# Steps of one tile of 128 edges in a three-layer graph attention kernel

### What does this kernel compute?

```python
xp = (x @ W).reshape(-1, H, C)                  # H = 8 heads, C = 32
a_src = einsum('nhc,hc->nh', xp, att_src); a_dst = einsum('nhc,hc->nh', xp, att_dst)
alpha = a_src[src] + a_dst[dst] + edge_attr @ w_e   # the third layer has no edge_attr
alpha = leaky_relu(alpha, 0.2)
m = segment_max(alpha, dst); ex = exp(alpha - m[dst])
denom = segment_sum(ex, dst)
out = segment_sum(xp[src] * (ex / denom[dst])[:, :, None], dst) + bias
# layer 1: relu before and after; layer 2: + x, layernorm; layer 3: + xn @ W_res,
# layernorm, gelu feed-forward of width 1024, layernorm
```

### What was edited?

A step has one tile instead of two: 1616 steps and tiles, 101 sweeps a layer. The table `of` holds four node ranges (or two block numbers) in a word, and a load's word is taken apart by division and remainder in the addresses. The three bf16 parts of `a_dst` are no longer added up by three matmuls of 8 columns a tile but by one of 24 and a VectorE sum over the three; the edge weights get 24 columns a tile too, of which 16 are zero. VectorE's accumulations are spread over more places of a sweep, and the turn of the normalised rows in the last layer comes later in it.

```diff
-J = 2
+J = 1
+W_PACK, W_BASE = 4, WINDOWS + 1
+B_PACK, B_BASE = 2, PAD_BLOCK + 1
...
-    psA = psum[:, 0, 0:G * H]
-    psO = psum[:, 0, P:3 * P]
+    psA = psum[:, 0, 0:3 * G * H].rearrange("p (t q h) -> p t q h", q=3, h=H)
+    psO = psum[:, 2, P:3 * P]
...
+        def unpacked(eng, word, pack, base):
+            _, v = nc.values_load_multi_w_load_instructions(
+                word, engines=[eng], min_val=0, max_val=base ** pack - 1, ...)
+            return [x // base ** r % base for x in v for r in range(pack)]
         def windows_of(eng, M, q):
-            a = M * S + q * (S // 4)
-            _, w = nc.values_load_multi_w_load_instructions(m["of"][0:1, a:a + S // 4], engines=[eng],
-                                                            min_val=0, max_val=WINDOWS)
-            return list(w)
+            at = (M * S + q * (S // 4)) // W_PACK
+            return unpacked(eng, m["of"][0:1, at:at + S // 4 // W_PACK], W_PACK, W_BASE)
...
-                        _, at = nc.values_load_multi_w_load_instructions(
-                            m["of"][32:33, M * S:(M + 1) * S], engines=[ENG.SP], min_val=0, max_val=PAD_BLOCK)
+                        at = unpacked(ENG.SP, m["of"][32:33, M * S // B_PACK:(M + 1) * S // B_PACK], B_PACK, B_BASE)
...
                     for half in range(2):
...
-                            for q in range(3):
-                                last = X.matmul(psA[:, t * H:(t + 1) * H], onehot_t[:, b, t, :],
-                                                a3[:, bass.ds(w[t // J], 1), q, :].rearrange("p o h -> p (o h)"),
...
+                            last = X.matmul(psA[:, t, :, :].rearrange("p q h -> p (q h)"), onehot_t[:, b, t, :],
+                                            a3[:, bass.ds(w[t // J], 1), :, :].rearrange("p o q h -> p (o q h)"),
...
                 def add_sources(M, between=None):
                     k = M % SLOTS
                     dve.wait_ge(pre_ready, M + 1)
+                    n = ch.inc(V.reduce_sum(alpha[:, :].rearrange("p (t h) -> p t h", h=H),
+                                            psA.rearrange("p t q h -> p t h q"), axis=AX.X))
                     dve.wait_ge(gathered[k], 16 * G * (M // SLOTS + 1))
+                    ch.wait(dve, n)
...
                     if more:
                         add_sources(M + 1, lambda: to(1))
+                    to(2)
                     quarter(2)
-                    to(2)
+                    to(3)
                     if more:
-                        tile_maxima(M + 1)
-                    to(3)
+                        tile_maxima(M + 1, lambda: to(4))
+                    to(5)
                     quarter(3)
-                    to(4)
+                    to(6)
                     if more:
-                        carries(M + 1)
+                        carries(M + 1, lambda: to(7))
...
-                    to(5)
+                    to(9)
                     if more:
-                        maxima(M + 1)
-                    to(6)
+                        maxima(M + 1, lambda: to(10), lambda: to(11))
+                    to(12)
...
-                    to(7)
+                    to(13)
                     if more:
-                        differences(M + 1)
+                        differences(M + 1, lambda: to(14))
+                    to(15)
...
-                    to(8)
+                    to(16)
```

More of the change, by code:

```diff
@@ L42 @@
 NO_NODE = 1 << 14
+W_PACK, W_BASE = 4, WINDOWS + 1
+B_PACK, B_BASE = 2, PAD_BLOCK + 1
+assert W_BASE ** W_PACK <= 1 << 24 and B_BASE ** B_PACK <= 1 << 24
+W_ONES = sum(W_BASE ** r for r in range(W_PACK))
+B_ONES = sum(B_BASE ** r for r in range(B_PACK))
 FF = 4 * F
@@ L125, in build @@
         m["flag_t"] = sb("flag_t", [P, TP], BF16)
-        m["of"] = sb("of", [33, STEPS], I32)
+        m["of"] = sb("of", [33, T // B_PACK], I32)
         m["n_of"] = sb("n_of", [1, TILES], I32)
@@ L145, in build @@
             m["wres"] = sb_early("wres", [P, KT, F])
-            m["webd"] = sb_early("webd", [P, 2, G // 2, H])
+            m["webd"] = sb_early("webd", [P, 2, G // 2, 3, H])
             m["b2"] = sb_early("b2", [P, F])
@@ L231, in start @@
         psI = psum[:, 4, :]
-        cuts = [(0, min(512, STEPS)), (min(512, STEPS), STEPS)]
+        cwr = sb("cwr", [W, W_PACK])
+        onr = sb("onr", [W, B_PACK])
+        half = T // B_PACK // 2
         with nc.Block() as block:
@@ L311, in _ @@
                 own(pool.memset(m["e_self"][:, :, :], 0.0))
+                own(pool.memset(m["webd"][:, :, :, :, :], 0.0))
                 own(pool.memset(m["a_dst3"][1][:, :, :, :], 0.0))
@@ L416, in _ @@
                 then(V.tensor_scalar(cw[:, :], m["pidx"][0:W, :], float(WINDOWS), None, ALU.subtract))
+                for r in range(W_PACK):
+                    ch.inc(V.tensor_scalar(cwr[:, r:r + 1], cw[:, :], float(W_BASE ** r), None, ALU.mult))
+                for r in range(B_PACK):
+                    ch.inc(V.memset(onr[:, r:r + 1], float(B_BASE ** r)))
                 ch.inc(V.tensor_scalar(cb[:, :], cb[:, :], float(PAD_BLOCK), None, ALU.subtract))
@@ L427, in _ @@
                 dve.wait_ge(ps_done, 3)
[L428 to L431, removed]
+                ch.inc(V.tensor_scalar(m["of"][0:1, 0:T // W_PACK], psum[0:1, 5, 0:T // W_PACK],
+                                       float(WINDOWS * W_ONES), None, ALU.add))
+                for c in range(2):
+                    ch.inc(V.tensor_scalar(m["of"][32:33, c * half:(c + 1) * half], psum[32:33, 6 + c, 0:half],
+                                           float(PAD_BLOCK * B_ONES), None, ALU.add))
                 ch.wait(dve)
@@ L440, in _ @@
                     then(V.reduce_sum(we[:, l, :], prod[:, l, :].rearrange("p (h c) -> p h c", c=C), axis=AX.X))
-                    then(V.tensor_tensor(m["webd"][:, l, :, :], mask[:, :, :],
+                    then(V.tensor_tensor(m["webd"][:, l, :, 0, :], mask[:, :, :],
                                          we[:, l, :].unsqueeze(1).to_broadcast([P, G // 2, H]), ALU.mult))
@@ L580, in step_tables @@
                 def step_tables():
-                    for c, (a, b) in enumerate(cuts):
-                        M.matmul(psum[0:1, 5 + c, 0:b - a], cw[:, :], inn[:, a * J:b * J:J])
-                        last = M.matmul(psum[32:33, 5 + c, 0:b - a], ones[0:W, 0:1], inb[:, a * J:b * J:J])
+                    for r in range(W_PACK):
+                        M.matmul(psum[0:1, 5, 0:T // W_PACK], cwr[:, r:r + 1], inn[:, r:T:W_PACK], start=r == 0,
+                                 stop=r == W_PACK - 1)
+                    for c in range(2):
+                        for r in range(B_PACK):
+                            last = M.matmul(psum[32:33, 6 + c, 0:half], onr[:, r:r + 1],
+                                            inb[:, c * half * B_PACK + r:(c + 1) * half * B_PACK:B_PACK], start=r == 0,
+                                            stop=r == B_PACK - 1)
                     last.then_inc(ps_done, 1)
@@ L751, in edges @@
             nmr2 = sb("nmr2", [P, 2])
+        def unpacked(eng, word, pack, base):
+            _, v = nc.values_load_multi_w_load_instructions(
+                word, engines=[eng], min_val=0, max_val=base ** pack - 1,
+                skip_runtime_bounds_check_because="setup packs the table from indices below the base")
+            return [x // base ** r % base for x in v for r in range(pack)]
         def windows_of(eng, M, q):
-            a = M * S + q * (S // 4)
-            _, w = nc.values_load_multi_w_load_instructions(m["of"][0:1, a:a + S // 4], engines=[eng],
-                                                            min_val=0, max_val=WINDOWS)
-            return list(w)
+            at = (M * S + q * (S // 4)) // W_PACK
+            return unpacked(eng, m["of"][0:1, at:at + S // 4 // W_PACK], W_PACK, W_BASE)
         def node_window(eng, i):
@@ L1059, in last_body @@
                     gelu_part(2)
-                    if turning is not None:
-                        front_turned(turning)
                     if M + 2 < MACROS:
@@ L1065, in last_body @@
                         gelu_part(3)
+                    if turning is not None:
+                        front_turned(turning)
                     if begun is not None:
@@ L1095, in logits @@
                     for half in range(2):
+                        t0 = half * G // 2
                         if has_ea:
[L1097 to L1100, removed]
-                            for q in range(3):
-                                last = X.matmul(psA[:, t * H:(t + 1) * H], onehot_t[:, b, t, :],
-                                                a3[:, bass.ds(w[t // J], 1), q, :].rearrange("p o h -> p (o h)"),
-                                                start=not has_ea and q == 0,
-                                                stop=q == 2 and (not has_ea or (t + 1) % (G // 2) == 0))
```

(42 more changed lines are left out.)

### What did one profiled run look like?

How to read it: one execution, slowest core, us unless ns; L and a number is a source line. 1 busy time by engine, 2 the same in 40 slices (tenths; PEclk the granted TensorE clock), 3 DMA queues, 4 the chain that set the end, 5 groups by cost and what they waited for, 6 DMA issues and landing times. The chain is left out here.

```text
span 6562.4 us, 133100 instructions
## 1 busy us (share of the span) xinstructions
PE 5057.9 (77%) x31591; PEld 3770.5 (57%) x31591; DVE 4365.7 (67%) x11869; ACT 4205.7 (64%) x8284; POOL 4770.6 (73%) x5044
## 2 busy tenths in 40 slices
PE   6677777777777577888888787867888888888887
PEld 5555555555555455555555555545666666666666
DVE  5666666666666566666676676656777767777775
ACT  4555555555555466666666666655777777777776
POOL 4777777777777577777777777757777777777773
PEclk8888888888888788888888888878899988898989
DMA  8655555555555455555555555545555555555553
GB/s 201 163 149 148 151 148 148 148 151 148 149 147 148 119 149 158 156 158 161 156 154 158 157 157 160 158 125 144 147 148 150 150 149 149 146 148 148 145 151 91
DMA packets 512560, 982.67 MB, mean 150 GB/s; under 512 B 131270, under 2 KB 311279, under 8 KB 511834
## 3 DMA queue, kind: packets, MB, share of 16 engines
q0 software_dynamic: 240816, 677.43, 38.5%
q1 hardware_dynamic: 271018, 296.73, 15.1%
HBM read 926.49 MB, written 47.15 MB: 148 GB/s over the span
## 5 line engine op out<-in xcount | busy, mean ns | idle before, releaser
L874 POOL DMA_INDIRECT gbuf_e<-htab,src_t x4992 | 4741.7, 950 | 1655.4 <-issue 1509.7
L1115 PE MATMUL psum<-gbuf_e,onehot_e 128*128 128x264 f32 (+1 forms) x9984 | 3096.7, 457 | 24.3 <-DVE gbuf_e L1300 22.5
L1115 PEld LDWEIGHTS psum<-gbuf_e,onehot_e 128*128 128x128 f32 x9984 | 2159.7, 225 | 478.6 <-issue 27.7
L1300 DVE TENSOR_TENSOR gbuf_e<-gbuf_e,psum 128x1024 f32<-128x1024 f32 x1248 | 1494.0, 1215 | 208.2 <-ACT psum L914 191.2
L889 ACT ACTIVATE onehot_e<-iota,nd_t 128x128 f32<-128x128 f32 x4992 | 1500.4, 388 | 40.3 <-PE psum L1115 39.5
L1311 DVE TENSOR_TENSOR acc<-acc,psum 128x264 f32 (+1 forms) x2496 | 1062.6, 426 | 604.1 <-PE psum L1115 541.0
L1121 PE MATMUL psum<-ident,alpha_e 128*128 128x128 f32 x312 | 129.3, 414 | 1008.6 <-DVE alpha_e L1330 1005.8
L1102 PE MATMUL psum<-a_dst,onehot_t_e 128*128 x14976 | 788.5, 170 | 117.7 <-ACT onehot_t_e L908 56.5
L1102 PEld LDWEIGHTS psum<-a_dst,onehot_t_e 128*128 128x128 bf16 x14976 | 696.8, 99 | 245.2 <-issue 140.0
L914 ACT ACTIVATE psum<-dif_e 128x128 f32<-128x128 f32 x312 | 87.1, 279 | 1165.6 <-DVE dif_e L1375 1136.6
L904 ACT ACTIVATE onehot_t_e<-dl_e,pidx 128x2048 bf16<-128x2048 bf16 x312 | 621.5, 1992 | 255.8 <-DMA dl_e<-nd_dram 255.8
(11 more groups left out here) (255 smaller groups left out, 4783.0 us busy)
## 6 DMA issues: line engine op xcount, KB each, us to landing
dl_e<-nd_dram SPq DMA_DIRECT2D x312, 512.0 KB
gbuf_e<-htab,src_t POOLq DMA_INDIRECT x4992
ea_e<-in_ea_b SPq DMA_DIRECT2D x1664, 16.0 KB
link_e<-link_dram SPq DMA_DIRECT2D x312, 64.5 KB
htab<-row_e SPq DMA_DIRECT2D x98, 132.0 KB
link_dram<-link SPq DMA_DIRECT2D x13, 516.0 KB, 7.5
htab<-acc SPq DMA_DIRECT2D x25, 264.0 KB
own_row_e<-htab SPq DMA_DIRECT2D x49, 132.0 KB
```

The source lines that it names most:

```text
L874: pool.indirect_dma_start(out=gbuf[:, M % SLOTS, t, 0:ROW], out_offset=None, in_=d["htab"][l], in_offset=bass.IndirectOffsetOnAxis(ap=m["s ...
L1115: last = X.matmul(psM[:, step % banks, 0:W], onehot[:, M % 2, t + j, :], gbuf[:, M % SLOTS, t + j, :], start=j == 0, stop=j == J - 1)
L1300: V.tensor_tensor(rows, rows, exP[:, t, :].unsqueeze(3).to_broadcast([P, 4, H, C]), ALU.mult).then_inc(weighted, 1)
```

### What were the times without the change?

| | before |
|---|---|
| time, median | 6562.44 us |
| profiled execution: own time / span | 6564.14 us / 6562.4 us |
| busy PE / PE weight load | 5057.9 us (77%) / 3770.5 us (57%) |
| busy DVE / ACT / POOL | 4365.7 us (67%) / 4205.7 us (64%) / 4770.6 us (73%) |
| granted TensorE clock, mean | 0.845 of full speed |
| DMA | 982.67 MB, 150 GB/s mean |

### What was expected?

GpSimd's gathers were taken to bound the kernel, with VectorE taking over in layer 2. Savings of 60 us each in layers 0 and 1 and about 30 in layer 2 sum to 150: 6410 us, range 6360 to 6560.

### Faster or slower?

| | before | after |
|---|---|---|
| time, median of 2 runs | 6562.44 us | 6948.31 us (6943.88 to 6952.73) |
| profiled execution's span | 6562.4 us | 6942.2 us |
| busy PE / DVE | 5057.9 / 4365.7 us | 5273.1 / 5349.7 us |
| busy ACT / POOL | 4205.7 / 4770.6 us | 4147.1 / 4640.9 us |

The account below looks back on a forecast made before the run.

Parts of the forecast that it names:

- GpSimd sets the pace, and three sweeps fewer give 60 us a layer: GpSimd's gathers limit layers 0 and 1 at 20.0 us a sweep; 101 sweeps instead of 104 save 60 us in each.
- VectorE's added work: Per sweep, 16 accumulations instead of 8 add 3.4 us and the logit sum about 0.6; busy 17.8 (layer 1), 18.8 (layer 2).
- Layer 2 becomes VectorE's, near 20.7 us a sweep, and the finer interleaving fills part of its wait for sums: In layer 2 VectorE sets the pace, its 2.3 us a sweep wait for TensorE's sums partly filled; saves about 30 us.
- The strongest way to the other side: One-tile accumulator banks make TensorE and VectorE wait at each step: layers 1 and 2 at 21.5 us a sweep, about 6640 us.
- within 2%: Outcome for the whole kernel: time within 2% of the kernel before, chance 0.32.
- slower by over 2%: Outcome for the whole kernel: over 2% slower than the kernel before, chance 0.16.
- Wider logit matmuls relieve TensorE, and divisions hide: Fewer, wider logit matmuls relieve TensorE, not the limit; address divisions run in the queues, mostly behind running instructions; no size given.

### Why was the prediction wrong?

The main cause: in layer 2, the last of the three, where three accumulator banks are left, a step of one tile lets TensorE run only three sums ahead of VectorE's additions, and the order of TensorE's queue turns that into waits of each engine for the other. (A bank holds a step's sum until VectorE has added it; the carries are short matmuls for which VectorE waits once in each sweep of 16 tiles.) The layer went from 20.4 to 24.7 us a sweep, 374 us in all, while the whole profiled span grew by 380. TensorE, which had not waited for additions there, waited 362.1 us for them. Three changes to the new kernel show it. A fourth bank there brought it to 23.4 us a sweep (6837.26 us in all) and that wait to 186.9 us. Moving the carries' matmuls ahead of the sums that wait for banks brought it to 23.5 (6827.96 us), with 304.6 us of the wait left. Cutting VectorE's additions to the cost of the eight earlier ones (64 of 272 columns, the rest left out) brought it to 22.8 (6752.51 us), so 1.9 of the 4.3 us hang on the length of VectorE's additions and 2.4 stay without it, with 348.8 us of the wait left. In the kernel before, with its two-tile steps, twice the additions cost only 0.9 us a sweep (6700.45 us), and with two banks in place of three, four tiles of depth, on top 1.1 (6731.52 us). The shares overlap and cannot be added, and no run joined two of the three changes: what they give together, and whether something else has a part in the 4.3 us, stays open.

Point by point:

- **GpSimd sets the pace, and three sweeps fewer give 60 us a layer.** Right in layer 0: 2087 to 2030 us. In layer 1 a loss of 12 us: 20.8 us a sweep where 20.0 was forecast. VectorE waited for gathers 21.6 us in that whole layer (197.3 before), so GpSimd no longer set its pace, although VectorE's busy time (1732.04 us in 101 sweeps, 17.1 each) was under the forecast 17.8.
- **VectorE's added work.** Sized well: an addition is 429 ns, the sum over the three parts 553 (the estimate was 0.6 us), busy time in layer 2 18.0 us a sweep (18.8 forecast). The forecast started from 14.8 us, from a window that holds the kernel's tail too; from the first to the last gather it was 14.4.
- **Layer 2 becomes VectorE's, near 20.7 us a sweep, and the finer interleaving fills part of its wait for sums.** This is the step that failed. It compared busy time with the period and took VectorE's idle time as free. A good part of it was the answer time of TensorE (waits of 217.6 us for sums and 49.5 for carries in the layer), and the change made that longer: VectorE's wait for carries rose from 49.5 to 184.3 us, and its wait for sums, which was to be filled in part, fell only from 217.6 to 158.0, while TensorE came to wait 362.1 us for additions. The 20.7 us itself was no sum: nothing was named for what lies between it and the 18.8 us of busy time.
- **The strongest way to the other side, one-tile banks make both engines wait at each step, 21.5 us a sweep and 6640 us.** The mechanism was the right one, but at 1.2% above the time before its 6640 us lay inside "within 2%"; slower by over 2%, which came, had 0.16 and no sum of its own. It was also not at each step: TensorE waited for additions 190 times in 101 sweeps of 16 steps. Its size was not read from the order of the instructions: TensorE has sums 0 to 11 ahead of the carries, sum 11 needs addition 8, and addition 8 stands directly ahead of VectorE's wait for the carries. That is a round trip in each sweep: VectorE waited there 1.8 us a sweep. It also named layer 1 with the same 21.5 us; there, with four banks and no feed-forward products, it was 20.8.
- **Wider logit matmuls relieve TensorE, and divisions hide.** They took it no less time: in layer 2 the 16 matmuls of a sweep, each with divisions in its address, took 2.7 us in the median, as the 48 had, two of which shared an address at a time. With three matmuls a tile put back, and an address worked out for each, they took 6.8 us, and the kernel 7512.64. On VectorE the address work hardly changed: loads and register work come to 4.1 us a sweep before (4 x 0.529, 8 x 0.190 and 8 x 0.064) and 4.0 after (4 x 0.304 and 16 x 0.172). What the divisions alone cost was not tried.
- **Not priced at all**: the start (+8 us), the gaps between layers (+9 and +15) and the tail (+21). What made them longer was not looked into.

The order of the turn of the normalised rows and VectorE's new places for its additions were part of the change too; undone one at a time they gave 6974.39 and 7153.52 us, so neither alone made the kernel slower.

That a one-tile sum takes a whole bank follows from its width: the Trainium skill, "PSUM — Partial Sum Buffer", section "The four PSUM rules", says that a matmul's output stays within one bank of 512 fp32 values. The trace agrees as far as it goes: each sum has 272 columns, so two would be 544, and three sums are in flight at most.

### What carries over to other kernels?

Before halving a step, count how many steps the producer may run ahead, and follow the queue: which step must be done before the next thing that the consumer waits for, and which release does that step need. If that release stands just ahead of the consumer's wait, a round trip enters each period, however much idle time the busy shares show. Where buffers are few, move the short message (here the carries) ahead of the work that waits for buffers.

### What did the runs show of the hardware?

TensorE's granted clock fell where it waited. Windows of the kernel after in layer 2, ahead of and behind the 3.32 us in which TensorE waited for a bank:

```profile
5499.70:5503.60 3.90, 3.79 (x16) 2.15 (x15) 3.55 (x13) 3.62 (x10) 2.94 (x4) 1.00 0.40 109
5506.90:5512.00 5.10, 5.01 (x13) 3.67 (x14) 2.15 (x7) 0.00 (x0) 2.50 (x3) 0.50 0.39 108
5512.00:5516.00 4.00, 4.00 (x11) 3.03 (x10) 2.03 (x7) 2.49 (x3) 0.00 (x0) 0.50 0.00 0
```

The granted clock was 1.00 (2.4 GHz) ahead of the wait and 0.50 (1.2 GHz) in the 9.1 us shown after it, in which TensorE was busy for 9.0; four matmuls of sums took 1.43 us ahead of it and 2.15 us behind it. The Trainium skill, "TensorE: Matmul & The Clock Gate", section "What's actually happening", tells of these two levels, the lower one after idle time. This trace agrees: 1.00 ahead of the wait of 3.32 us, 0.50 behind it.

Over layer 2 the mean clock fell from 0.88 in the kernel before to 0.80, a sum matmul rose from 445 to 497 ns (4500 to 6450 us of each kernel), and TensorE's busy time from 16.6 to 19.3 us a sweep, with 32 matmuls fewer in it. VectorE's wait for the carries ended at a clock of 0.50 in 47 of 99 sweeps, after 2.3 us on average, and at 1.00 in the other 52, after 1.4; in the kernel before it ended at 1.00 in 102 of 103, after 0.4. So the fallen clock goes with longer waits, but the wait grew at full clock too. How much of the 4.3 us a sweep hangs on the clock was not tried.

Division in an address is register work on the engine's queue. The register operations of the logit matmuls and of VectorE's additions (count, then minimum, median and maximum in ns), in the kernel before and in the kernel after:

```profile
L1102 PEldq FUSED_REGOPS  x2301: 46/46/51, 4500.0 to 6444.9; - x192
...
L1311 DVEq FUSED_REGOPS  x666: 57/64/64, 4501.7 to 6443.3; - x167
```

```profile
L1122 PEldq FUSED_REGOPS  x1248: 92/116/144, 4515.3 to 6449.8; - x179
...
L1328 DVEq FUSED_REGOPS  x1170: 116/172/195, 4502.6 to 6445.9; - x195
```

The median went from 46 to 116 ns on TensorE's queue, where one operation had served two matmuls and now serves one, and from 64 to 172 ns on VectorE's, one for each addition.
